# Halves of the chunk products beside the cross attention, and zeros for the unused ring rows by DMA

## The chip, the cores and the metric

The kernel runs on all 8 NeuronCores of one Trainium2 chip. Each core computes 128 of the 1024 tokens, with all keys and values of all three attentions made on every core again. The metric is the device time in microseconds of the slowest core; it was 499.8 us as the median of 3 runs (498.52 to 500.21).

## The reference

Two blocks of a transformer run one after the other over x (1024 tokens of width 128), with a context of 6404 rows of width 128. Cut to what matters:

```python
# block 0: 16 heads of width 8
h = layer_norm(x) * (1 + scale_msa) + shift_msa        # from silu(cond) @ ada_w
x = x + mha(h @ Wq, h @ Wk, h @ Wv) @ self_o_w * gate_msa      # "own": 1024 keys
q = layer_norm(x, norm2_g, norm2_b) @ q_w
k, v = split(context @ kv_w + kv_b)
x = x + mha(q, k, v) @ cross_o_w                               # "cross": 6404 keys
x = x + gelu(modulated(layer_norm(x)) @ mlp_w1) @ mlp_w2 * gate_mlp
# block 1
q  = ada_ln(x, cond) @ Wq
kv = ada_ln(context, cond) @ Wkv
x = x + mha(q, k, v) @ Wp                                      # "last": 6404 keys
```

## The kernel before

The three attentions (own, cross, last) are each an object with 8 pairs of heads. An attention goes batch by batch (`attend`): a batch is up to four tiles of 128 keys of one pair, so own has 2 batches per pair and 16 in all, cross and last have 13 per pair and 104 in all. For batch g TensorE computes the scores of batch g+1 (L1087), waits for ScalarE's exponentials of batch g (L622) and multiplies them by the values (`sum_values`, L1107). The softmax's maximum per query and head is found ahead: an event (`event`) is a product of queries by 512 keys (L1070) whose maximum VectorE takes (L806), or a turn that puts the finished maxima into three rows of the queries. Events run some chunks ahead of the batches (`events_upto`), own 5, the others 8, so the first score of maxima of a pair comes long before its batches.

Keys are split into three bf16 parts and stored to DRAM by chunks of 512 rows: ScalarE copies the product out twice (`keys_out`, L566, and `first_part_out`, L574), then VectorE (L771 to L773) or GpSimd (L515 to L519) makes the other parts. A ring of 4 SBUF buffers `ring` (names keys) holds the keys of a pair: per half of the partitions 3 rows of ones and 48 rows of key parts, 51 of 64 rows (`ROWS_USED`); the other 13 rows are unused, but the first two pairs of cross and last are multiplied with 128 rows against padded queries, so these rows have to hold zeros there. GpSimd clears all four buffers ahead of the first attention: 8 memsets each (`PIECES`, L503). SyncE loads the rows of ones (`load_ones`, L404) only when a buffer is cleared.

Three orders are written out by hand. SyncE's queue: the stores of the own chunks (L371), a context load, ones and keys of own pairs 0 to 3 (L388), the last context load (L348), the late weights (L414), two blocks of nat (L364), then the keys of own pairs 4 to 7, each after the scores of the pair that held its buffer, then the cross keys. GpSimd's queue: own roots, ones of the values, the clearings, then for each cross chunk the split of those beside an attention and the store (L527). And the plan `BESIDE`, which puts steps into batches: chunks 7 to 12 of cross are made beside the own attention, chunks 2 to 12 of last beside the cross attention, one chunk each 8 batches (`STEP`). For chunk k of these, at g = 8k: row statistics on VectorE in batches g to g+3, their end in g+4, the turn of its rows in g+11 (L973), its keys product in g+13 (L991), the part of it that ScalarE copies last in g+14, its values product, four matmuls, in g+17 (L1001). ScalarE takes these steps one batch behind in cross. Keys and values of a chunk beside go through one PSUM bank.

The first chunks are projected ahead of the own attention. VectorE splits the two own chunks, then the token queries (L786 to L789), and TensorE places the queries (L1032) before it projects the next chunk.

## Time and profile before

| | |
|---|---|
| median of 3 runs | 499.8 us |
| the profiled execution | 498.4 us |
| its span on the slowest cores (1 and 6) | 496.6 us |
| spans of the other cores | 486.5 us (core 4), the rest 491.8 to 493.9 us |
| TensorE, weight loads | 435.5 us (88%), 207.6 us (42%) |
| VectorE | 363.0 us (73%) |
| ScalarE | 304.7 us (61%) |
| GpSimd | 125.0 us (25%) |
| chain that ended last | PE 61%, DVE 27%, issue 4%, ACT 4%, POOL 2%, DMA 2% |

The page and the timelines are those of core 1 unless another core is named; all times are microseconds from the first instruction of the core. A share of busy time is a mean over stages: the head (to about 50 us), the own attention (to about 105), the cross attention (to about 308) and the last one (from about 345) have different limits. In timelines, the bracket behind an instruction is the idle time of its engine before it and what ended it; "issue" means that the engine waited for nothing that the profile shows, which may be a DMA.

### The profile page before, as it was taken

To read this page: it belongs to the slowest core of one execution; us is meant where nothing else is said; L and a number is where in the kernel's file an instruction comes from. 1 tells how busy PE (TensorE), PEld (TensorE's weight loads), DVE (VectorE), ACT (ScalarE), POOL (GpSimd) and SP (SyncE) were. 2 spreads that over 40 slices of the span, in tenths; PEclk is the share of its full clock that TensorE was granted. 3 is DMA by queue.
4 is the path that set the end of the run, shared out by engine and by line. 5 is a ranking of instruction groups with operands and counts; after the bars stand their busy time and mean duration, and the time that the engine had idled before them with its cause. 6 is when DMAs were issued, how large, how long until landed. Compare 5 with 4: busy or idle time off the path is not lost.

```text
span 496.6 us, 11481 instructions; the slowest of 8 cores (486.5 to 496.6 us)
## 1 busy us (share of the span) xinstructions
PE 435.5 (88%) x4644; PEld 207.6 (42%) x4644; DVE 363.0 (73%) x870; ACT 304.7 (61%) x385; POOL 125.0 (25%) x172
## 2 busy tenths in 40 slices
PE   5767699878999999999999898887999999999885
PEld 5455254334434444444444443432344444444432
DVE  5768758727999888888888700397999999999801
ACT  1627156633447878787877788222467777677684
POOL 3933054570422434444444321000000000000000
PEclk9879569999999999999999989997999999999989
DMA  7358954994305564828111106993052562400000
GB/s 199 114 155 172 230 132 110 167 218 81 106 2 89 89 119 88 128 83 141 33 44 34 34 33 95 137 140 46 1 83 47 74 98 44 62 2 3 1 1 7
DMA packets 16685, 42.72 MB, mean 86 GB/s; under 512 B 3756, under 2 KB 10032, under 8 KB 14944
## 3 DMA queue, kind: packets, MB, share of 16 engines
q1 hardware_dynamic: 15224, 37.06, 39.8%
q0 software_dynamic: 1408, 4.92, 3.6%
q8 instruction: 37, 0.61, 0.6%
q14 instruction: 16, 0.13, 0.1%
HBM read 31.28 MB, written 10.69 MB: 85 GB/s over the span
## 4 chain that ended last, share of the span: by engine, by line
PE 61%; DVE 27%; issue 4%; ACT 4%; POOL 2%; DMA 2%; SPq 0%; POOLq 0%; DVEq 0%; ACTq 0%
PE ps L1107 20%; DVE max_part L806 18%; PE ps L1070 16%; PE ps L1087 10%; PE ps L991 5%; PE ps L1001 4%; ACT probs L622 2%; DVE kp L772 2%; PE ps L973 2%; DMA w<-in_w 2%; PE ps L1118 1%; DVE kp L773 1%; DVE kr L771 1%; PE ps L1032 1%; PE ps L1008 1%
## 5 line engine op out<-in xcount | busy, mean ns | idle before, releaser
L806 DVE TENSOR_REDUCE max_part<-ps 128x1 f32<-128x512 f32 (+2 forms) x422 | 279.4, 698 | 44.8 <-PE ps L1070 41.4
L622 ACT ACTIVATE probs<-ps 128x1024 f32<-128x1024 f32 (+1 forms) x224 | 224.7, 1009 | 104.1 <-PE ps L1087 103.2
L1107 PE MATMUL ps<-probs,last_values 128*17 128x256 f32 x816 | 67.0, 395 | 2.2 <-ACT probs L622 1.6
L1107 PE MATMUL ps<-probs,cross_values 128*17 128x256 f32 x816 | 65.7, 387 | 1.4 <-ACT probs L622 1.3
L1087 PE MATMUL ps<-cross_queries,keys 51*128 51x128 bf16 x816 | 62.4, 220 | 0.2 <-DVE cross_queries L800 0.2
L1070 PE MATMUL ps<-keys,last_queries 51*128 51x512 bf16 (+1 forms) x156 | 57.3, 377 | 2.1 <-DVE max_part L806 2.0
L1070 PE MATMUL ps<-keys,cross_queries 51*128 51x512 bf16 (+1 forms) x156 | 53.9, 375 | 5.8 <-DVE max_part L806 2.3
L1087 PE MATMUL ps<-last_queries,keys 51*128 51x128 bf16 x816 | 54.0, 221 | 0.5 <-DVE last_queries L800 0.5
L471 POOL TENSOR_TENSOR rstd<-mv,minus_half 128x4 f32<-128x4 f32 (+2 forms) x19 | 17.3, 912 | 106.7 <-DVE mv L726 106.7
L1087 PEld LDWEIGHTS ps<-cross_queries,keys 51*128 51x128 bf16 x816 | 38.3, 94 | 10.6 <-issue 8.9
L1087 PEld LDWEIGHTS ps<-last_queries,keys 51*128 51x128 bf16 x816 | 36.4, 95 | 12.8 <-issue 9.8
L1070 PE MATMUL ps<-keys,padded_queries 128*128 128x512 bf16 (+1 forms) x104 | 35.9, 391 | 5.5 <-DVE max_part L806 3.1
L858 DVE TENSOR_REDUCE num<-ps 128x16 f32<-128x64 f32 x24 | 4.2, 215 | 48.4 <-PE ps L1118 48.4
L515 POOL TENSOR_TENSOR kr<-kf,kp 128x512 f32<-128x512 f32 (+1 forms) x19 | 21.0, 1104 | 60.6 <-ACT kp L574 60.6
L1070 PEld LDWEIGHTS ps<-keys,cross_queries 51*128 51x128 bf16 x156 | 14.5, 93 | 46.0 <-issue 23.6
L566 ACT ACTIVATE kf<-ps,cols 128x512 f32<-128x512 f32 (+1 forms) x28 | 18.9, 674 | 21.0 <-PE ps L991 19.2
L1070 PEld LDWEIGHTS ps<-keys,last_queries 51*128 51x128 bf16 x156 | 14.5, 93 | 39.6 <-DVE max_part L806 32.8
L1008 PE MATMUL ps<-place,ident 128*128 128x512 bf16 x94 | 26.0, 381 | 1.2 <-DVE max_part L806 0.7
L1107 PEld LDWEIGHTS ps<-probs,last_values 128*17 128x17 f32 x816 | 14.0, 96 | 24.1 <-issue 17.2
L1107 PEld LDWEIGHTS ps<-probs,cross_values 128*17 128x17 f32 x816 | 14.0, 95 | 22.4 <-issue 12.9
L519 POOL TENSOR_TENSOR kp<-kr,kp 128x512 bf16<-128x512 f32 (+1 forms) x19 | 21.0, 1105 | 1.5
L1070 PEld LDWEIGHTS ps<-keys,padded_queries 128*128 128x128 bf16 x104 | 9.6, 97 | 27.9 <-DVE max_part L806 19.5
(140 smaller groups left out, 478.8 us busy)
## 6 DMA issues: line engine op xcount, KB each, us to landing
keys<-last_k_parts SPq DMA_DIRECT2D x48, 200.1 KB, 9.1
keys<-cross_k_parts SPq DMA_DIRECT2D x24, 200.1 KB, 7.2
cross_k_parts<-kp POOLq DMA_DIRECT2D x12, 384.0 KB, 10.7
last_k_parts<-kp SPq DMA_DIRECT2D x12, 384.0 KB, 2.9
keys<-cross_k_parts SPq DMA_DIRECT2D x24, 160.0 KB, 12.5
nat<-in_ctx SPq DMA_DIRECT2D x12, 256.0 KB, 2.9
keys<-own_k_parts SPq DMA_DIRECT2D x48, 32.0 KB, 3.8
last_values<-in_ctx_t SPq DMA_DIRECT2D x1, 1024.0 KB, 7.9
```

Of the source, the lines that this page charges most:

```text
L471: nc.gpsimd.tensor_tensor(rstd[:, slot, 0:tiles], mv[:, slot, 0:tiles, 1], minus_half[:, 0:tiles], ALU.pow).then_inc(sem("roots"), 1)
L515: nc.gpsimd.tensor_tensor(kr[:, i, r], kf[:, i, r], parts(0), ALU.subtract).then_inc(sem("pool_split"), 1)
L519: nc.gpsimd.tensor_tensor(parts(2), kr[:, i, r], parts(1), ALU.subtract).then_inc(split_done(c)[0], 1)
L566: nc.scalar.activation(kf[:, c.index % 2, 0:c.rows], ps[:, banks(c)[1], 0:c.rows], ACT.Identity, bias=KEYS[c.at.name][1])
L622: nc.scalar.activation(probs[:, g % 2, :, 0:n, :].rearrange("p s t q -> p s (t q)"), src, ACT.Exp, scale=SCALE).then_inc(sem(f"{at.name}_e ...
L806: nc.vector.tensor_reduce(max_part[:, p % 2, half, k:k + 1], src.rearrange("p b n -> p (b n)"), AX_X, ALU.max).then_inc(sem(f"{at.name}_ma ...
L991: nc.tensor.matmul(ps[:, banks(c)[1], 0:c.rows], KEYS[c.at.name][0], source(c)[:, 0:c.rows], start=True, stop=True).then_inc(sem("keyed"), 1)
L1001: last = nc.tensor.matmul(ps[0:r, banks(c)[2], t * P:(t + 1) * P], source(c)[:, t * P:t * P + r], VALUES[c.at.name], start=True, stop=True)
L1008: nc.tensor.matmul(ps[:, M_BANK + 1, :], ident16[:, :], place[:, 0:2, 0:2, :].rearrange("p s j r -> p s (j r)"), start=True, stop=True)
L1070: last = nc.tensor.matmul(ps[:, bank + k, 0:width], q, ring[n % SLOTS][rows, at.ring_at + c0:at.ring_at + c0 + width], start=True, stop=True)
L1087: last = nc.tensor.matmul(ps[:, S_BANK + 2 * (g % 2) + half, n * P:(n + 1) * P], keys[rows_of(half), at.ring_at + t * P:at.ring_at + (t + ...
L1107: last = nc.tensor.matmul(ps[32 * n:32 * n + VW, O_BANK, 0:2 * P], values[at.name][:, t, p, :], probs[:, g % 2, :, n, :], start=(t < TILES ...
```

## The change

It does two things. The 32 memsets of the ring go, and with them the wait in `load_ones`. In their place SyncE issues 8 DMAs of zeros, one for the 13 unused rows of each half of each buffer, columns 0 to 6404, from a new DRAM input of 13 x 3202 f32 words; they stand behind the nat loads of the first two chunks of last and ahead of own pair 4. The first score of the cross attention waits for them. The columns behind 6404 are cleared by GpSimd later, as before.

The products of the chunks made beside the cross attention come in two halves. Keys: the first 256 rows in batch g+13, the rest in g+14, one matmul each. Values: two tiles in g+16 and two in g+17. ScalarE's `keys_out` belongs to the second half and moves with it to g+14, where `first_part_out` is. The batches of finish stay as they were (g = 2 modulo 8). The own attention's plan is unchanged.

```diff
@@ -59,11 +59,10 @@
 CUT = 10 * CHUNK
 HEAD = 2
 HEAD_AT = 4
-PIECES = 8
 PADDED = 2
 IDLE = {"finish": 1, "heads": 4, "heads_t": 1, "turn": 8, "queries": 2, "place": 5, "first": 3, "maxima": 2}
 
-STEP, TURN_AT, KEYS_AT, VALUES_AT = 8, 11, 13, 17
+STEP, TURN_AT, KEYS_AT, VALUES_AT = 8, 11, 13, 16
 TOKEN_SLOT = 2
 CTX_LOADS = [0, 2, 5, 9, 13]
 
@@ -186,12 +185,14 @@
             BESIDE["cross"][g + t].append(("row_statistics", c, t))
         BESIDE["cross"][g + TILES].append(("statistics", c, 0))
         BESIDE["cross"][g + TURN_AT].append(("turn", c, 0))
-        BESIDE["cross"][g + KEYS_AT].append(("keys", c, 0))
+        BESIDE["cross"][g + KEYS_AT].append(("first keys", c, 0))
+        BESIDE["cross"][g + KEYS_AT + 1].append(("keys", c, 1))
         BESIDE["cross"][g + KEYS_AT + 1].append(("part", c, 0))
-        BESIDE["cross"][g + VALUES_AT].append(("values", c, 0))
+        BESIDE["cross"][g + VALUES_AT].append(("first values", c, 0))
+        BESIDE["cross"][g + VALUES_AT + 1].append(("values", c, 1))
     for k in range(FINISHES):
         g = finish_from(CROSS, k)
-        g += -(g - VALUES_AT - 1) % STEP
+        g += -(g - VALUES_AT - 2) % STEP
         BESIDE["cross"][g].append(("finish", k, 0))
         BESIDE["last"][finish_from(LAST, k)].append(("finish", k, 0))
 
@@ -399,7 +400,6 @@
             load_ctx_t(2)
 
             def load_ones(i):
-                sp.wait_ge(sem("rows_cleared"), 1 + (i + 1) * PIECES)
                 for half in range(2):
                     sp.dma_start(ring[i][HALF * half:HALF * half + PARTS, :].bitcast(F32), a["ones"]
                                  ).then_inc(sem(f"ones_loaded{i}"), 16)
@@ -414,6 +414,9 @@
             sp.dma_start(w[:, W_EARLY:, :], a["w"][:, W_EARLY:, :]).then_inc(sem("w_loaded"), 16)
             for c in chunks["last"][:HEAD]:
                 load_nat(c)
+            for r in ring:
+                for first in (ROWS_USED, HALF + ROWS_USED):
+                    sp.dma_start(r[first:first + HALF - ROWS_USED, 0:CTX].bitcast(F32), a["zeros"]).then_inc(sem("rows_zeroed"), 16)
             for p in range(SLOTS, PAIRS):
                 load_pair(OWN, p)
 
@@ -497,13 +500,7 @@
             pool.wait_ge(sem("own_q_normed"), 1)
             ones_and_zeros(pool, OWN, 4)
             nc.gpsimd.memset(padded[:, :, :].bitcast(F32), 0.0).then_inc(sem("rows_cleared"), 1)
-            wide_cols = CTX_TILES * P // PIECES
-            for i, r in enumerate(ring):
-                for k in range(PIECES):
-                    nc.gpsimd.memset(r[:, k * wide_cols:(k + 1) * wide_cols].bitcast(F32), 0.0
-                                     ).then_inc(sem("rows_cleared"), 1)
-                if i == 0:
-                    ones_and_zeros(pool, CROSS, 4)
+            ones_and_zeros(pool, CROSS, 4)
             step = 0
 
             def split(c):
@@ -977,7 +974,7 @@
             def source(c):
                 return h_t[:, c.index % 2, :] if c.normed else ctx_t[:, c.first:c.first + c.rows]
 
-            def project_keys(c):
+            def project_keys(c, parts=(0, 1)):
                 if c.normed:
                     pe.wait_ge(sem("h_t_ready"), normed_before(c) + 1)
                 else:
@@ -988,19 +985,25 @@
                 if c.index >= 2 and not c.beside:
 
                     pe.wait_ge(sem("keys_out"), c.index - 1)
-                nc.tensor.matmul(ps[:, banks(c)[1], 0:c.rows], KEYS[c.at.name][0], source(c)[:, 0:c.rows],
-                                 start=True, stop=True).then_inc(sem("keyed"), 1)
-
-            def project_values(c):
-                if c.beside:
+                first = 0 if 0 in parts else min(2 * P, c.rows)
+                end = c.rows if 1 in parts else min(2 * P, c.rows)
+                product = nc.tensor.matmul(ps[:, banks(c)[1], first:end], KEYS[c.at.name][0], source(c)[:, first:end],
+                                           start=True, stop=True)
+                if 1 in parts:
+                    product.then_inc(sem("keyed"), 1)
+
+            def project_values(c, parts=(0, 1)):
+                if c.beside and 0 in parts:
 
                     pe.wait_ge(sem("keys_out"), c.index + 1)
-                elif c.index >= 2:
+                elif c.index >= 2 and not c.beside:
                     pe.wait_ge(sem("values_out"), c.index - 1)
                 for t, r in enumerate(c.tiles):
-                    last = nc.tensor.matmul(ps[0:r, banks(c)[2], t * P:(t + 1) * P], source(c)[:, t * P:t * P + r],
-                                            VALUES[c.at.name], start=True, stop=True)
-                last.then_inc(sem("valued"), 1)
+                    if t // 2 in parts:
+                        last = nc.tensor.matmul(ps[0:r, banks(c)[2], t * P:(t + 1) * P], source(c)[:, t * P:t * P + r],
+                                                VALUES[c.at.name], start=True, stop=True)
+                if 1 in parts:
+                    last.then_inc(sem("valued"), 1)
 
             def keep_busy(at, where):
 
@@ -1062,6 +1065,7 @@
                     pe.wait_ge(sem(f"{at.name}_q_placed"), 1 + PLACED.index(next(g for g in PLACED if p in g)))
                     if at is CROSS and p == 0:
                         pe.wait_ge(sem("pads_zeroed"), SLOTS)
+                        pe.wait_ge(sem("rows_zeroed"), 16 * 2 * SLOTS)
                 for k, c in enumerate(chunks):
                     c0, width = c * CHUNK, at.chunk_width(c)
                     rows, q = rows_of(half), queries[at.name][rows_of(half), p, :]
@@ -1170,10 +1174,14 @@
                             finished = c + 1
                         elif what == "turn":
                             turn_rows(c)
+                        elif what == "first keys":
+                            project_keys(c, (0,))
                         elif what == "keys":
-                            project_keys(c)
+                            project_keys(c, (1,) if at is CROSS else (0, 1))
+                        elif what == "first values":
+                            project_values(c, (0,))
                         elif what == "values":
-                            project_values(c)
+                            project_values(c, (1,) if at is CROSS else (0, 1))
                             made = c.index + 1
                     events(at.events_upto(g))
                     sum_values(at, g)
@@ -1285,7 +1293,7 @@
     x, context = v["x"][0], v["ctx_1024"][0]
     whole = CTX // P * P
     shared = {
-        "x_all": x.reshape(-1, P, P).transpose(1, 0, 2), "w": w, "cols": cols, "rows": rows, "place": place, "ones": ones, "ctx_t": context.T,
+        "zeros": np.zeros((HALF - ROWS_USED, CTX // 2), np.float32), "x_all": x.reshape(-1, P, P).transpose(1, 0, 2), "w": w, "cols": cols, "rows": rows, "place": place, "ones": ones, "ctx_t": context.T,
         "ctx": context[:whole].reshape(-1, P, P).transpose(1, 0, 2), "ctx_rest": context[whole:],
     }
     shared = {n: np.ascontiguousarray(s) for n, s in shared.items()}
```

## Rows read from the trace of the kernel before

**Rows 1.** Chain that ended last, core 1: start us, us, what.

```profile
19.45 8.63 DVE kp L772
```

**Rows 2.** Timeline of GpSimd, core 1: start us, us, instruction, shapes, count.

```profile
18.70 9.10 POOL L503 MEMSET keys<- 128x408 f32 x24
```

**Rows 3.** Timeline of VectorE, core 1.

```profile
17.66 0.43 DVE L772 CAST kp<-kr 128x512 bf16<-128x512 f32 x1
...
29.36 0.29 DVE L789 TENSOR_TENSOR qp<-qr,qp 128x128 bf16<-128x128 f32 x1
```

**Rows 4.** Timeline of VectorE, core 4.

```profile
18.00 0.68 DVE L772 CAST kp<-kr 128x512 bf16<-128x512 f32 x1
...
20.29 0.29 DVE L789 TENSOR_TENSOR qp<-qr,qp 128x128 bf16<-128x128 f32 x1
...
22.07 0.69 DVE L773 TENSOR_TENSOR kp<-kr,kp 128x512 bf16<-128x512 f32 x1
```

**Rows 5.** Line 1185 on cores 4, 1, 3: ns, first to last start us.

```profile
L1185 PE MATMUL ps<-ident,heads x3: 327/327/328, 96.8 to 482.9; 128*128 128x128 f32 x3
...
L1185 PE MATMUL ps<-ident,heads x3: 328/329/329, 105.3 to 493.0; 128*128 128x128 f32 x3
...
L1185 PE MATMUL ps<-ident,heads x3: 328/328/328, 101.1 to 488.2; 128*128 128x128 f32 x3
```

**Rows 6.** Timeline of TensorE, core 4; in brackets the idle time before.

```profile
51.53 0.68 PE L1087 MATMUL ps<-own_queries,keys 51*128 51x128 bf16 x8
...
62.10 0.58 PE L1070 MATMUL ps<-keys,own_queries 51*128 51x512 bf16 x1 [3.38 <-issue]
```

**Rows 7.** Timeline of SyncE's DMA issues, core 4.

```profile
37.27 0.60 SPq L414 DMA_DIRECT2D w<-in_w  x1
37.91 1.50 SPq L364 DMA_DIRECT2D nat<-in_ctx  x2
```

**Rows 8.** DMA issues, core 4: count, KB each, median us to landing.

```profile
w<-in_w SPq DMA_DIRECT2D x1, 960.0 KB, 21.0
```

**Rows 9.** Stretches of core 4: busy us by engine, PEclk, DMA share, GB/s.

```profile
20.00:30.00 10.00, 9.45 (x74) 7.45 (x74) 6.58 (x15) 7.46 (x14) 9.34 (x21) 1.00 0.71 223
...
50.00:60.00 10.00, 8.52 (x76) 4.30 (x75) 6.64 (x22) 7.27 (x11) 6.39 (x7) 0.91 0.93 186
...
44.00:48.00 4.00, 3.63 (x22) 1.71 (x22) 3.70 (x11) 0.86 (x1) 0.00 (x0) 0.50 0.95 293
```

**Rows 10.** Timeline of GpSimd, core 4.

```profile
27.50 1.83 POOL L527 DMA_DIRECT2D cross_k_parts<-kp  x2
```

**Rows 11.** Timeline of TensorE beside the cross attention, core 1.

```profile
162.58 0.63 PE L1107 MATMUL ps<-probs,cross_values 128*17 128x256 f32 x8
...
163.83 0.63 PE L1107 MATMUL ps<-probs,cross_values 128*17 128x256 f32 x8
```

**Rows 12.** Chain that ended last in the cross stage, core 1.

```profile
158.62 1.05 PE ps L991 x2
...
165.31 1.09 PE ps L1001 x8
...
278.22 0.65 PE ps L973 x4
```

**Rows 13.** Line 991, 150 to 160 us, core 1: ns, first to last start.

```profile
L991 PEld LDWEIGHTS ps<-h_t,w x2: 186/188/189, 158.5 to 158.7; 128*128 128x128 f32 x2
```

**Rows 14.** Timeline of VectorE beside the cross attention, core 1.

```profile
167.31 1.29 DVE L806 TENSOR_REDUCE max_part<-ps 128x1 f32<-128x512 f32 x2 [0.87 <-PE ps L1070]
...
174.00 0.69 DVE L806 TENSOR_REDUCE max_part<-ps 128x1 f32<-128x512 f32 x1 [0.72 <-PE ps L1070]
```

**Rows 15.** Waits, 158 to 285 us, core 1: us in all, times, longest.

```profile
DVE max_part L806 <- PE ps L1070: 16.7, 30, 1.0
```

**Rows 16.** Timeline of ScalarE beside the cross attention, core 1.

```profile
159.71 0.69 ACT L566 ACTIVATE kf<-ps,cols 128x512 f32<-128x512 f32 x1
...
282.62 0.69 ACT L566 ACTIVATE kf<-ps,cols 128x512 f32<-128x512 f32 x1
```

## The prediction

> **What bounds the kernel now.** I read the spans of the cores first, then the chain that ended last, then the two stretches the change touches, as timelines. The slowest cores (1 and 6, 496.6 us, the page's span) set the time, and core 4 is done at 486.5 (the table of spans). The profiled execution took 498.4 us, 1.8 above the span of its slowest core and 1.4 below the median of 499.8; I work on the span and add the difference to the median.
>
> In the head of the kernel one piece of the chain stands out: a cast of VectorE that takes 8.63 us [rows 1]. The same cast took 0.43 us one chunk earlier [rows 3]. It starts while GpSimd begins 24 clearings of the ring, 9.10 us in one run [rows 2], and ends with them. Behind it stand the query split of the first attention, TensorE's placing of the queries, and so everything. On core 4 the same cast took 0.68 us beside the same clearings, and the query split began its last step at 20.29 us, against 29.36 on core 1 [rows 3, 4]. So core 4 shows what the head does without the stall. Its own attention ended (first transpose of the heads) at 96.8 us, against 105.3 on core 1 and 101.1 on core 3; from there to the third such transpose it is 386.1, 387.7 and 387.1 us [rows 5]. Whatever the first attention gains or loses is thus carried to the end unchanged.
>
> But core 4 was 9.1 us ahead at 29 us and of that kept 8.5 against core 1 and only 4.3 against core 3. The profile says where it lost: TensorE stood 3.38 us ahead of a score of the maxima at 62.10 [rows 6]. Counting the events of the plan, this is the first of pair 4, whose keys SyncE may load only after the scores of pair 0 (done about 52.2, [rows 6]). On the same queue ahead of it lie the last context load, the late weights (issued 37.27) and two blocks of nat (37.91) [rows 7]. The weights took 21.0 us to land [rows 8], until 58.3, and the DMA engines were 93% busy from 50 to 60 [rows 9]. Pair 4 waited for a backlog, not for scores.
>
> **Part one: the clearings go.** 32 memsets leave GpSimd. Their own time (24 of them 9.10 us, [rows 2]) hides nowhere that matters; what counts is the cast. 8.63 - 0.43 = 8.2 us leave the chain on seven cores, all with a cast of this length; core 4 gains the 0.25 us of its cast and up to 1 us in the ones around. GpSimd's stores of the first two chunks, which on core 4 queued behind the clearings until 27.50 [rows 10], go out as soon as the chunks are split; the first was split there at 22.8 [rows 4]. The wait of load_ones for the clearings also goes; the store of the second own chunk, ahead of it on SyncE, was the later one on seven cores, so this alone is worth nothing.
>
> The Trainium skill (SBUF — State Buffer, section "SBUF: two separate sides") says that VectorE in its two-port modes and GpSimd take one port pair as an exclusive lock, held for a whole instruction. By that rule the cast would wait for one clearing, about 0.4 us, and the change would be worth under 1 us here; the trace disagrees in size on seven cores, where the cast waited for some 22 clearings in a row, and agrees in kind.
>
> **Part two: eight DMAs of zeros.** Each is 13 rows of 12,808 bytes, 166.5 KB; 1.33 MB in all. They stand on SyncE behind the two nat loads and ahead of pair 4. SyncE's issue time for them (0.4 to 0.6 us each, as its neighbours [rows 7]) ends well before pair 4 may be issued. Their transfer isn't hidden: they enter the very backlog that already made core 4 wait. No row shows this DMA. The fastest stretch of large loads gave 293 GB/s at 95% busy, the whole of 50 to 60 us 186 GB/s [rows 9]. That is 1.33 MB / 293 = 4.5 us to 1.33 / 186 = 7.2 us. I take 5.5, nearer the fast end, as the rows are long like those of the context and the weights. Against it stands the earlier store of the first chunks: from 20 to 30 us the engines were only 71% busy, so 2.9 us of room [rows 9], and one 384 KB store fits. I take 1.5 us off (0 to 2.5).
>
> The Trainium skill (DMA: Bandwidth & Descriptors, section "Why a DMA increments its semaphore by 16 and not by 1") says that a DMA is spread over the largest number of engines up to 16 that divides its slowest dimension, so 13 here. By that the three others stay idle in each and 5.5 would be 5.5 x 16 / 13 = 6.8 us; no row before shows a DMA of 13 rows.
>
> The sum for a core without the cast's stall: the first score of pair 4 at 62.1 - 1.5 + 5.5 = 66.1. The slowest starters are later: on core 1 the last step of the query split began at 29.36 [rows 3] and would begin at 21.2, 0.9 after core 4's 20.29 [rows 4]; for cores that start a little later than core 1 I take 1.1. So the own attention ends at 96.8 + 1.1 - 1.5 + 5.5 = 101.9, and 0.5 for the spread of the granted clock behind the stall (TensorE is at half clock for some us after it; core 4 shows one such stretch): 102.4, against 105.3 now. **Gain 2.9 us**, not 8.2: 5.3 of the 8.2 and more come back as a wait for pair 4, about 7 us instead of none on core 1 (range: 96.8 + 0 - 2.5 + 4.5 = 98.8, gain 6.5; 96.8 + 1.1 + 0 + 7.2 + 2 = 107.1, loss 1.8).
>
> The new wait for rows_zeroed stands before the first score of the cross attention, some 40 us after the DMAs have landed: nothing.
>
> **Part three: halves beside the cross attention.** A normal batch costs TensorE 1.25 us when nothing holds it (the sums at 162.58 and 163.83 [rows 11]), and VectorE 1.3 us for two maxima, plus the row statistics in four batches of eight. In the chain the values product of a chunk takes 1.09 us, its keys product 1.05, the turn of its rows 0.65 [rows 12]. VectorE lacks a score for 0.87 us after the values product and for 0.72 after the keys product [rows 14]. From 158 to 285 us it lacks scores 30 times, 16.7 us in all [rows 15]. From the keys copy of one chunk to that of the ninth after it, eight batches take (282.62 - 159.71) / 9 = 13.66 us [rows 16]. TensorE's own need is 8 x 1.25 + 1.09 + 1.05 + 0.65 = 12.8, and the second key product brings two more weight loads of 0.19 us [rows 13], one of which the matmuls before it may hide. So even perfect smoothing frees 0.7 us per chunk, over 10 chunks 7 us. Halving frees less: a burst of 1.09 minus the slack of about 0.2 gave 0.87; a half of 0.55 gives 0.3, but the next half comes before TensorE has caught up and gives 0.4. For values this is 0.7 for 0.87, and as they now fall in two batches with statistics, where VectorE is slower, 0.5. For keys 0.65 for 0.72. That is about 0.45 per chunk, part of which the added load takes back; I take **0.3 x 10 = 3 us** (from -2.1, only one added load for each of 11 chunks, to 7).
>
> One thing speaks against it. keys_out moves by a batch and now stands in ScalarE's queue directly with first_part_out, 0.69 us each [rows 16], between two exps. Behind them waits the next exp, and for that TensorE's sum. The first values product, which waits for the same first_part_out, falls into just this gap and fills it with 0.55 us. So the two cover each other; without this cover 0.6 us would be lost per chunk.
>
> Split and stores follow first_part_out, which stays in its batch; finish stays in its batch as well. The last chunks run beside a tail in which VectorE has no maxima left, worth nothing.
>
> **Sum.** 2.9 + 3.0 = 5.9 us: span 490.7, median 499.8 - 5.9 = 493.9.
>
> **The rivals.** (a) The zeros are hidden: the backlog is drained when pair 4 comes, as earlier stores and 293 GB/s leave room. Then only core 4's present wait is left: its 96.8 plus 1.1 is 97.9, gain 7.4; with part three 10.4, 489.4 us. Against it: core 4 waits 3.38 us without any zeros. (b) Part three brings nothing or costs 2.1, because TensorE is the bound in this stretch and ScalarE's pair of copies starves it: 499.8 - 2.9 + 0 to 2.1 = 496.9 to 499.0. For it: about 13.0 of 13.66 us are TensorE's. (c) All of the bursts vanish: 7 us, with 2.9 gives 489.9. (d) Slower: the zeros run far below the large loads, as each touches few rows. It takes place in the same queue ahead of pair 4. Parts one and two together give a loss from a transfer time of 5.5 + 2.9 = 8.4 us on (159 GB/s), and with part three's 3 us the whole change from 11.4 us on (117 GB/s); at half the 50-to-60 rate, 93 GB/s, it is 14.3 us, 5.9 lost, and with part three's 3 gained 502.7. (e) The cast's 8.63 us have another cause than the clearings; on core 4 both overlapped without it. Then the head stays as it is, the zeros drain during the stall, and only part three counts: 496.8. Against it: the cast ends within 0.3 us of the last clearing.
>
> **How the numbers follow.** Forecast 0.60, (a) 0.14, (b) 0.12, (c) 0.05, (d) 0.06, (e) 0.03. Predicted 493.9. The forecast's own ends: gains of 1 to 9.5. The range leaves out (d) and the best corner: 488.5 to 499.0. The measurement can tell about 0.3%, 1.5 us. Faster by more: the forecast but for a corner (0.57), (a), (c), and over half of (b): 0.83; slower: (d) mostly and a corner of the forecast: 0.07; the same: 0.10.
>
> **What would show it.** Cast of the second own chunk at 0.43 on all cores; the query split's last step at about 21; GpSimd's first store at about 23. A wait of TensorE of 6 to 8 us ahead of the first score of pair 4, at 65 to 68 us, on all eight cores, with half clock behind it; the first heads transpose of the slowest core at 101 to 104. If that wait is under 4 us, (a) holds. In the cross stage a period of 13.2 to 13.5 us, VectorE's waits behind values below 0.5 us; ScalarE's two copies side by side and no wait of TensorE over 0.3 us there. The forecast falls if the zeros take over 8.4 us or the period doesn't move.

## The result and the profile after

The changed kernel takes 503.6 us (median of 6 runs, 502.1 to 504.5) against 500.0 us for the kernel before beside it (6 runs, 497.2 to 504.0): ratio 1.010, 95% interval 1.007 to 1.013. It is about 1% slower, where 493.9 was forecast (the two medians alone give 1.007). The profiled execution took 502.64 us, the span of its slowest core (core 3) is 500.8. In some runs of a kernel the cores of a die show a lower granted clock and the time is some per cent longer; such runs are left out of the times below, which leaves two of the kernel before (498.8 and 500.8 us) in the first group of experiments.

VectorE's timeline on core 3 answers to [rows 3] (start us, us, engine, line, operation):

```profile
19.02 0.43 DVE L769 CAST kp<-kr 128x512 bf16<-128x512 f32 x1
...
20.73 0.29 DVE L786 TENSOR_TENSOR qp<-qr,qp 128x128 bf16<-128x128 f32 x1
```

GpSimd's timeline there, to [rows 2] and [rows 10]:

```profile
24.14 0.98 POOL L524 DMA_DIRECT2D cross_k_parts<-kp  x1 [8.98 <-DVE kp L770]
```

So the head is what was forecast: the cast of the second own chunk is at 0.43 us, on all eight cores, the query split begins its last step at 20.73 on core 3 instead of 29.36 on core 1 before, the first store leaves at 24.1. Yet the own attention ends later than before. The transpose of the heads on cores 3, 4 and 1, to [rows 5]:

```profile
L1193 PE MATMUL ps<-ident,heads x3: 327/327/328, 109.2 to 496.9; 128*128 128x128 f32 x3
...
L1193 PE MATMUL ps<-ident,heads x3: 328/328/332, 105.7 to 493.1; 128*128 128x128 f32 x3
...
L1193 PE MATMUL ps<-ident,heads x3: 327/328/328, 106.5 to 492.6; 128*128 128x128 f32 x3
```

Core 4, which had no stall to lose, goes from 96.8 to 105.7. The slowest goes from 105.4 (before, core 6; core 1 had 105.3) to 109.5 (core 5). From the own end to the third transpose it is 387.7 us on core 3 and 386.6 in the median of the cores (before 387.5). Almost the whole loss lies ahead of 110 us.

Where, is in the chain that ended last, core 3 (start us, us, what):

```profile
36.49 15.13 DMA keys<-own_k_parts
51.71 0.58 PE ps L1074
...
64.30 10.41 issue
74.71 0.58 PE ps L1074
```

and in TensorE's timeline: the first score of own pair 2 and that of pair 4 on core 3, and that of pair 4 on core 4, to [rows 6]:

```profile
51.71 0.58 PE L1074 MATMUL ps<-keys,own_queries 51*128 51x512 bf16 x1 [4.66 <-DMA keys<-own_k_parts]
74.71 0.58 PE L1074 MATMUL ps<-keys,own_queries 51*128 51x512 bf16 x1 [10.41 <-issue]
...
70.19 0.58 PE L1074 MATMUL ps<-keys,own_queries 51*128 51x512 bf16 x1 [11.80 <-issue]
```

The wait for pair 4 is on all eight cores, 7.75 to 11.80 us long, and ends at 69.6 to 75.0 us. "Issue" means that no releaser was found; what TensorE needs there are the keys of pair 4, and the landings show it: on each of the eight cores the last of the six loads of pair 4 lands 0.09 us before the score. On core 3 that is 18.8 us after its issue at 55.8 (SyncE's loads of `keys`, 53 to 57 us):

```profile
DMA to landing us min/median/max: 5.9/12.8/18.8
```

A second wait stands near 50 us on five cores (2, 3, 5, 6, 7), 3.6 to 5.9 us, for the keys of pair 2. SyncE's queue on core 3 shows both, to [rows 7]:

```profile
36.98 0.86 SPq L404 DMA_DIRECT2D keys<-in_ones  x2
37.88 2.72 SPq L389 DMA_DIRECT2D keys<-own_k_parts  x6
40.64 0.42 SPq L349 DMA_DIRECT2D last_values<-in_ctx_t  x1
41.11 0.43 SPq L414 DMA_DIRECT2D w<-in_w  x1
41.59 1.03 SPq L365 DMA_DIRECT2D nat<-in_ctx  x2
42.66 3.88 SPq L419 DMA_DIRECT2D keys<-in_zeros  x8
53.59 2.63 SPq L389 DMA_DIRECT2D keys<-own_k_parts  x6
```

Pair 4 (the last row) is issued at 53.59 and its first score runs at 74.71, 21.1 us later. On core 4 before it was issued at 47.88 and ran at 62.10, 14.2 later; SyncE's queue there, where the row counts all four late pairs:

```profile
47.88 26.64 SPq L388 DMA_DIRECT2D keys<-own_k_parts  x24
```

The late weights landed 25.1 us after their issue, to [rows 8]:

```profile
w<-in_w SPq DMA_DIRECT2D x1, 960.0 KB, 25.1
```

and the DMA engines are full from 44 to 48 and from 50 to 60 us, at 165 and 236 GB/s, where core 4 before moved 293 from 44 to 48. Stretches of core 3 (busy us by engine, PEclk, DMA share, GB/s), to [rows 9]:

```profile
44.00:48.00 4.00, 1.83 (x4) 0.35 (x4) 3.17 (x7) 0.00 (x0) 0.00 (x0) 0.50 1.04 165
50.00:60.00 10.00, 8.29 (x64) 4.08 (x65) 4.62 (x13) 4.30 (x6) 2.90 (x3) 0.64 1.02 236
```

Beside the cross attention the halves do part of what they were to do. VectorE's timeline on core 3, to [rows 14]: behind a half of the keys (the first two rows) it lacks a score for about 0.3 us instead of 0.72, behind this first half of the values (the last row) for 0.69 instead of 0.87, and now behind each half.

```profile
178.54 0.69 DVE L803 TENSOR_REDUCE max_part<-ps 128x1 f32<-128x512 f32 x1 [0.30 <-PE ps L1074]
...
180.27 0.69 DVE L803 TENSOR_REDUCE max_part<-ps 128x1 f32<-128x512 f32 x1 [0.32 <-PE ps L1074]
...
182.87 0.69 DVE L803 TENSOR_REDUCE max_part<-ps 128x1 f32<-128x512 f32 x1 [0.69 <-PE ps L1074]
```

Its waits from 161 to 288 us (us in all, times, longest) are more in number and in all than the 16.7 us before, to [rows 15]:

```profile
DVE max_part L803 <- PE ps L1074: 18.2, 43, 2.4
```

The period, by the copies of the keys on ScalarE, isn't one number. Read from one copy to the next it is the same to 0.05 us on every core in all but the third and sixth periods:

```
period          1     2      3            4     5     6            7     8     9
before, core 1  13.41 14.05  13.34        14.32 13.38 13.41        13.92 13.75 13.33
before, others  same  same   13.35-14.45  same  same  13.41-13.98  same  same  same
after, core 3   13.05 14.13  16.03        13.32 13.58 13.60        13.26 13.09 13.64
after, others   same  same   15.42-16.25  same  same  13.41-14.72  same  same  same
```

### The profile page after: what moved, and what is told of

It is laid out like the page before. It is cut to its first block, busy times and chain, and to the rows that moved or that the text cites. A ratio compares the mean times of both kernels' runs of the same rounds, so it can differ in the third digit from the quotient of the medians.

```text
span 500.8 us, 11502 instructions; the slowest of 8 cores (495.5 to 500.8 us)
## 1 busy us (share of the span) xinstructions
PE 432.6 (86%) x4666; PEld 208.2 (42%) x4666; DVE 355.3 (71%) x870; ACT 302.4 (60%) x385; POOL 112.7 (23%) x140
## 4 chain that ended last, share of the span: by engine, by line
PE 60%; DVE 20%; issue 6%; DMA 5%; ACT 3%; SPq 2%; POOL 2%; POOLq 0%; DVEq 0%; ACTq 0%
PE ps L1111 20%; DVE max_part L803 16%; PE ps L1074 15%; PE ps L1091 10%; PE ps L990 5%; PE ps L1003 4%; DMA keys<-own_k_parts 3%; ACT probs L619 2%; PE ps L970 2%; SPq L389 2%; DMA w<-in_w 1%; PE ps L1011 1%; PE ps L1122 1%; DMA own_k_parts<-kp 1%; PE ps L1048 1%
## 5 line engine op out<-in xcount | busy, mean ns | idle before, releaser
L1091 PE MATMUL ps<-cross_queries,keys 51*128 51x128 bf16 x816 | 59.7, 218 | 0.2 <-DVE cross_queries L797 0.2
L1074 PE MATMUL ps<-keys,cross_queries 51*128 51x512 bf16 (+1 forms) x156 | 52.1, 374 | 4.6 <-DVE max_part L803 1.8
L855 DVE TENSOR_REDUCE num<-ps 128x16 f32<-128x64 f32 x24 | 4.1, 213 | 45.8 <-PE ps L1122 45.8
L1074 PE MATMUL ps<-keys,own_queries 51*128 51x512 bf16 x32 | 13.3, 461 | 20.5 <-issue 10.4
L563 ACT ACTIVATE kf<-ps,cols 128x512 f32<-128x512 f32 (+1 forms) x28 | 18.8, 671 | 19.8 <-PE ps L990 18.0
L1011 PE MATMUL ps<-place,ident 128*128 128x512 bf16 x94 | 27.4, 398 | 1.2 <-DVE max_part L803 0.7
## 6 DMA issues: line engine op xcount, KB each, us to landing
cross_k_parts<-kp POOLq DMA_DIRECT2D x12, 384.0 KB, 12.7
last_k_parts<-kp SPq DMA_DIRECT2D x12, 384.0 KB, 3.1
keys<-cross_k_parts SPq DMA_DIRECT2D x24, 160.0 KB, 10.7
```

Source lines behind the costliest of these rows:

```text
L563: nc.scalar.activation(kf[:, c.index % 2, 0:c.rows], ps[:, banks(c)[1], 0:c.rows], ACT.Identity, bias=KEYS[c.at.name][1])
L1011: nc.tensor.matmul(ps[:, M_BANK + 1, :], ident16[:, :], place[:, 0:2, 0:2, :].rearrange("p s j r -> p s (j r)"), start=True, stop=True)
L1074: last = nc.tensor.matmul(ps[:, bank + k, 0:width], q, ring[n % SLOTS][rows, at.ring_at + c0:at.ring_at + c0 + width], start=True, stop=True)
L1091: last = nc.tensor.matmul(ps[:, S_BANK + 2 * (g % 2) + half, n * P:(n + 1) * P], keys[rows_of(half), at.ring_at + t * P:at.ring_at + (t + ...
```

## The experiments

The questions: what the zeros cost, and whether by their amount or their place; what the halves are worth alone; whether the cast's 8.6 us come from clearings that follow each other without a gap. The kernels were run in two groups, each on one chip: the first four are one group, the others the second. In the first group the ratios to the kernel before have wide intervals, and they lie 1.0 to 1.8% below what the medians give against its two runs (by these "zeros without the halves" is 1.012 and "zeros behind the last own pair" 0.990). So they are given, but nothing here rests on them; kernels of that group are compared with each other. "Whole" in what follows is with undivided products. In the edits, "..." stands for code left out.

**Zeros without the halves.** Parts one and two alone: the halves of the change undone.

```diff
-STEP, TURN_AT, KEYS_AT, VALUES_AT = 8, 11, 13, 16
+STEP, TURN_AT, KEYS_AT, VALUES_AT = 8, 11, 13, 17
-BESIDE["cross"][g + KEYS_AT].append(("first keys", c, 0))
-BESIDE["cross"][g + KEYS_AT + 1].append(("keys", c, 1))
+BESIDE["cross"][g + KEYS_AT].append(("keys", c, 0))
 ...
```

> The kernel before with parts one and two alone: no clearings, eight DMAs of zeros ahead of own pair 4, whole products beside the cross attention. Theory A (the zeros in the DMA backlog are the whole loss): TensorE waits 8 to 12 us ahead of the first score of pair 4, the own attention ends on the slowest core at about 109 against 105.3 before, the time is 3 to 4 us above before (ratio 1.006 to 1.008). Theory B (the halves and the one stall of TensorE inside a sum near 197 us cost the time): the ratio is below 1.002 and all of the loss shows in the run with the halves alone.

505.6 us (502.6 to 505.9), ratio 1.002 [0.993, 1.011]; by the medians 5.8 us above the kernel before, where 3 to 4 had been expected. The own attention ends at 101.8 to 112.3 us, all eight cores wait 8.2 to 12.4 us for pair 4 (its first score at 67.8 to 73.5), two also wait for pair 2. The loss of the change is in parts one and two, and part three neither makes it nor makes it good: from the own end to the third transpose the median of the cores is 387.2 us here and 386.6 with the halves.

The wait costs more than its length. On core 0, the slowest here, the granted clock is 0.50 in every stretch of 5 us from 65 to 100 us, behind a wait of 10.82 us that ends at 69.2; one of them (the clock is the third number from the end):

```profile
85.00:90.00 5.00, 5.00 (x25) 2.18 (x24) 2.30 (x8) 2.45 (x4) 2.10 (x3) 0.50 1.04 152
```

From the first score of pair 4 to the own end this core took 43.1 us, the others of this kernel 33.9 to 40.7; the seven cores before that didn't wait for pair 4 took 32.05 to 32.06, core 4 before 34.7.

**Halves without the zeros.** The clearings stay on GpSimd, and with them the wait in `load_ones`; no zeros by DMA; part three as in the change.

```diff
-for r in ring:
-    for first in (ROWS_USED, HALF + ROWS_USED):
-        sp.dma_start(r[first:...], a["zeros"]).then_inc(sem("rows_zeroed"), 16)
+for i, r in enumerate(ring):
+    for k in range(PIECES):
+        nc.gpsimd.memset(r[:, ...], 0.0).then_inc(sem("rows_cleared"), 1)
 ...
```

> The kernel before with part three alone: clearings as before, products in halves beside the cross attention. Theory A: the head is that of before (cast of 8.6 us, own attention ending at 101 to 105), the period of eight batches is 13.5 us against 13.66, and the time is within 1 us of before (ratio 0.998 to 1.002); a stall of TensorE of 1.2 to 2 us inside one sum takes back what the period gives. Theory B: ratio 1.006 or more. My forecast had 3 us gained here (0.994).

Inconclusive as a time: ratio 0.986 [0.956, 1.015], from 497.7 and 504.4 us, of which only the first has a granted clock of 0.95 or more on all cores. Its profile tells more. Six cores (all but 2 and 3) have a granted clock of 0.954 to 0.969, and from the own end to the third transpose these take 384.3 to 386.5 us, median 386.2, against 387.5 before: 1.3 us for the halves. On cores 1 and 6 the cast took 0.68 us beside the same clearings; these two had no wait for pair 4 over 0.6 us either, ended the own attention at 91.4 and 91.3 us and have spans of 481.7 and 481.2, the shortest of the profiled run, 9 to 13 us below the four others of the six. On core 3 the cast began just as early, 0.47 us after the start of the clearings, and was held all the same:

```profile
17.99 8.92 DVE L774 CAST kp<-kr 128x512 bf16<-128x512 f32 x1
```

**Zeros behind the last own pair.** As the first, but the eight DMAs are issued after the loads of own pairs 4 to 7, where nothing of the own attention queues behind them.

```diff
-for r in ring:
-    for first in (ROWS_USED, HALF + ROWS_USED):
-        sp.dma_start(..., a["zeros"])...
 for p in range(SLOTS, PAIRS):
     load_pair(OWN, p)
+for r in ring:
+    for first in (ROWS_USED, HALF + ROWS_USED):
+        sp.dma_start(..., a["zeros"])...
```

> As zeros_only, but the eight DMAs of zeros are issued behind the loads of own pairs 4 to 7. Theory A: their 1.33 MB leave the backlog ahead of pair 4, TensorE's wait there falls from about 10 us to 3 to 6 us, the own attention ends at 101 to 104 on the slowest core, and the time is 1 to 4 us below before (ratio 0.992 to 0.998). Rival C (the backlog comes from pulling the whole head 8 us forward, so that stores, context and weights meet; the zeros add little): the wait stays at 8 us or more and the ratio is above 1.002.

494.9 us (494.3 to 495.2), ratio 0.973 [0.965, 0.981], and 10.7 us less than with the zeros in the change's place, same group, same bytes; by the medians 4.9 us below the kernel before, where 1 to 4 had been expected. The own attention ends at 90.4 to 101.3 us, in the median of the cores at 96.7 instead of 107.1. On core 3 the first score of pair 4:

```profile
63.52 0.58 PE L1072 MATMUL ps<-keys,own_queries 51*128 51x512 bf16 x1 [3.05 <-issue]
```

against, with the zeros ahead of it:

```profile
70.19 0.58 PE L1072 MATMUL ps<-keys,own_queries 51*128 51x512 bf16 x1 [9.00 <-issue]
```

Pair 4 was issued at 48.60 and 48.56 in these two, so on this core 6.7 us lie between the scores by the zeros alone; it is the core where the two kernels differ least, see the table below. Four cores still wait 3.1 to 4.0 us for pair 2: that wait doesn't come from the zeros.

**Half of the zeros.** Only two of the four buffers get zeros, 0.67 MB; the rest of the ring is left as it is, so this kernel leaves part of the change's work out.

```diff
-for r in ring:
+for r in ring[:PADDED]:
-pe.wait_ge(sem("rows_zeroed"), 16 * 2 * SLOTS)
+pe.wait_ge(sem("rows_zeroed"), 16 * 2 * PADDED)
```

> As zeros_only, but only buffers 0 and 1 get zeros (the padded queries read no others): four DMAs, 0.67 MB, at the same place. Theory A: half of the difference between zeros_only and late_zeros_whole is gained, so the ratio lies midway (about 1.000 to 1.003) and TensorE's wait for pair 4 is 2.5 to 3 us shorter than in zeros_only. Rival C: no difference from zeros_only beyond 1 us.

502.5 us (498.8 to 504.7), ratio 0.988 [0.976, 0.999]. It lies between the two, nearer to all zeros: 3.1 of the 10.7 us are gained. Its waits lie between as well (2.5 to 8.5 us, first score of pair 4 at 64.7 to 70.2), and so does its own end, at 102.7 in the median of the cores, 4.4 of the 10.4 us earlier. Behind that, 1.9 us go again (389.1 against 387.2 us to the third transpose); seven of its cores have the stop of TensorE that the account of part three below speaks of.

The price of the zeros, from the issue of pair 4 by SyncE to the landing of the last of its six loads:

```
issue of pair 4 to its landing, us          least  median  most  cores
before (core 4, the core without stall)            14.1          1
no zeros ahead, whole (late)                10.5   12.0    14.8  8
half of the zeros ahead (0.67 MB)           15.9   17.4    19.3  8
all zeros ahead, whole (1.33 MB)            20.7   21.3    23.9  8
no zeros ahead, the change (late)            9.1   12.9    15.8  8
all zeros ahead, the change (1.33 MB)       19.6   20.9    22.6  8
```

The cost is about in proportion to the bytes: 5.3 us for four DMAs, 8.0 (the change) to 9.2 (whole) for eight, 1.0 to 1.3 us each. 1.33 MB / 9.2 us is 145 GB/s. If the cores with and without a wait for pair 2 are compared apart, all zeros cost 9.6 and 8.2 us. A table of only those cores that waited for pair 4 would give 7 us; but without zeros ahead these are only three cores, all with loads slower than the median.

**The change with the zeros behind the last own pair.** Same edit on the changed kernel, halves in.

> The changed kernel (halves included) with the zeros issued behind the loads of own pairs 4 to 7. Against late_zeros_whole it adds part three. Theory A: part three is worth 0.5 to 1 us: from the end of the own attention to the end a core takes 386.5 us against 387.3, and the time is 0 to 1.5 us below that of late_zeros_whole. My forecast had 3 us. The pause of TensorE of 1.2 us inside one sum near 190 us appears here and not in late_zeros_whole.

492.1 us (490.4 to 493.6), ratio 0.985 [0.977, 0.992]; own end at 91.6 to 99.5. From there to the third transpose it is 384.0 to 388.7 us, median 386.0; the medians of the two whole kernels with late zeros are 387.5 and 387.6. The halves give 1.5 us by this, 0.9 by the change against the kernel before, 1.3 by the halves without the zeros and 0.6 by the change against the zeros without the halves; the cores of one kernel differ by 1.6 us and more. The times of the two (492.1 and 494.9) are of different groups and can't be set against each other. I had expected the stop of TensorE of over 1 us (see below, part three) here and not with whole products. It is here on seven cores, 0.64 to 1.46 us, but with whole products and late zeros it stands on cores 1 and 6 too, 0.87 and 1.36 us. On core 4 the third period came without it, 195.86 - 181.68 = 14.18 us:

```profile
181.68 0.68 ACT L563 ACTIVATE kf<-ps,cols 128x512 f32<-128x512 f32 x1
195.86 0.68 ACT L563 ACTIVATE kf<-ps,cols 128x512 f32<-128x512 f32 x1
```

**Ones early.** As "zeros behind the last own pair", and the eight DMAs of ones, which were interleaved with the loads of the own keys, go out at 7.5 to 10.6 us, right behind `wide`.

```diff
+for i in range(SLOTS):
+    load_ones(i)
 ...
-load_ones(0)
 wait_keys(OWN)
 for p in range(SLOTS):
-    if p:
-        load_ones(p)
     load_pair(OWN, p)
```

> As late_zeros_whole, but the eight DMAs of ones (3 rows of 13 KB each) are issued at 7 us, right behind the load of wide, instead of one pair ahead of each own pair. Theory D (the ones, three rows each, hold up the own pairs behind them on SyncE's queue): TensorE's wait of 3 to 5 us near 50 us, for the keys of own pair 2, goes on all cores, SyncE reaches the last context load 3 us sooner, and the own attention ends 2 to 4 us earlier than in late_zeros_whole. Rival E (that wait comes from the stores and the context load sharing the engines): the wait near 50 us stays.

488.9 us (487.9 to 491.3), ratio 0.980 [0.974, 0.987]: the shortest time of all kernels run, and 3.3 us below the change with late zeros, which is in the same group. The own attention ends at 90.3 to 96.2. The wait for pair 2 is gone on all cores, and of the waits for pair 4 one of 2.27 us is left:

```profile
61.84 0.58 PE L1071 MATMUL ps<-keys,own_queries 51*128 51x512 bf16 x1 [2.27 <-issue]
```

SyncE loads own pairs 0 to 3 and then the last context block without the ones in between (the context load begins at 38.08 on core 3, with late zeros alone at 41.09):

```profile
24.56 13.48 SPq L394 DMA_DIRECT2D keys<-own_k_parts  x24
38.08 0.62 SPq L347 DMA_DIRECT2D last_values<-in_ctx_t  x1
```

Against late zeros alone the slowest own end moves from 101.3 to 96.2, the median of the cores from 96.7 to 92.7. The keys of pair 2 land at 36.5 to 45.8 us instead of 39.0 to 51.1, and those of pair 4 9.2 us after their issue (median) instead of 12.0. So the wait for pair 2 belongs to the order of the queue ahead of it, in which six DMAs of 38 KB stand between the pairs. How many cores have it varies: with late zeros four of eight in the whole kernel and one of eight in the change, here none.

**Zeros early.** As the last, but the zeros stand right behind the ones too, from 11 us on, before anything of the own attention.

> As early_ones_whole, but the eight DMAs of zeros too are issued at about 11 us instead of behind own pair 7. The DMA engines of the changed kernel are idle from about 14 to 19 us. Theory A: 1.33 MB at 140 GB/s, the price seen between late_zeros_whole and zeros_only, is 9.5 us, of which some 5 fit into the idle stretch; the rest delays the stores of the own keys and the second context load, so the time lies 0 to 4 us above early_ones_whole. If the zeros delay nothing, they equal early_ones_whole.

501.6 us (500.9 to 504.2, 10 runs), ratio 1.006 [1.003, 1.009]: 12.8 us slower than with the same eight DMAs behind the last own pair, where 0 to 4 had been expected. SyncE's queue on core 2, and the chain:

```profile
11.09 5.39 SPq L368 DMA_DIRECT2D keys<-in_zeros  x8
19.00 2.18 SPq L380 DMA_DIRECT2D own_k_parts<-kp  x2
21.21 0.48 SPq L347 DMA_DIRECT2D last_values<-in_ctx_t  x1
42.94 11.32 SPq L397 DMA_DIRECT2D keys<-own_k_parts  x24
```

```profile
21.21 24.04 DMA last_values<-in_ctx_t
```

Count, KB each, median us to landing, the same core:

```profile
last_values<-in_ctx_t SPq DMA_DIRECT2D x1, 1024.0 KB, 24.0
...
own_k_parts<-kp SPq DMA_DIRECT2D x2, 384.0 KB, 21.8
```

Without the zeros ahead (ones early) these took 6.5 and 5.2 us. TensorE stands still for 13.12 us, until 45.30, for the context; the own loads wait until 42.94 for the stores. There is then no wait for pair 4 left, but the own attention ends at 102.1 to 108.6, about as with the zeros at the change's place. Neither of the two places tried in the first 50 us is free.

**Clearings with gaps.** The kernel before, and GpSimd waits after each clearing until it is done before it begins the next.

```diff
 nc.gpsimd.memset(r[:, k * wide_cols:...], 0.0).then_inc(sem("rows_cleared"), 1)
+pool.wait_ge(sem("rows_cleared"), 2 + i * PIECES + k)
```

> The kernel before with one thing added: GpSimd waits for each clearing of the ring to end before it starts the next (32 waits). No zeros, no halves. Theory F (the cast is held only because GpSimd's clearings follow one another without a gap): the cast takes 0.4 to 1 us on all eight cores, as on core 4 of the run before, the own attention ends at 96 to 101 us and the time is that of late_zeros_whole, 494 to 496. Rival G (the cast and the clearings exclude one another whatever lies between them): it still takes 8 us or more and the time is that of before.

499.4 us (496.2 to 502.2), ratio 1.000 [0.997, 1.005]. The cast is at 0.80 to 1.30 us on all eight cores; on core 0:

```profile
17.66 1.30 DVE L773 CAST kp<-kr 128x512 bf16<-128x512 f32 x1
```

```profile
18.19 12.54 POOL L503 MEMSET keys<- 128x408 f32 x24
31.03 2.50 POOL L528 DMA_DIRECT2D cross_k_parts<-kp  x3 [0.31 <-POOL keys L503]
```

So the 8.6 us need clearings without a gap between them: the same 24 clearings, 0.14 us further apart (12.54 against 9.10 us), let the cast through. One difference beside the gaps remains: the cast begins 0.03 or 0.53 us ahead of the 24 clearings here, 0.47 to 0.76 us behind their start before. But it ends after the second of them has begun, and the query split's cast (L789), which begins well inside the 24, takes 0.42 us on core 1. And yet the time doesn't move, where 494 to 496 had been expected. The own attention ends at 98.2 to 103.4, with waits of 3.2 to 5.3 us before pair 0's first scores (2.4 to 2.9 in the kernel before), and all eight cores wait for pair 4, 2.5 to 7.4 us; its keys land 15.0 to 18.1 us after their issue, more than with late zeros (10.5 to 14.8), without a byte of zeros. On core 5:

```profile
67.46 0.58 PE L1071 MATMUL ps<-keys,own_queries 51*128 51x512 bf16 x1 [4.80 <-issue]
```

A stall of 8 us was taken out without a byte added, and the transfers took most of it back: 2.0 us of the slowest own end (105.4 to 103.4) were kept, and nothing that the time shows. Why the transfers are slower here than with late zeros, no run settles.

## Why the prediction was wrong

**Part one** came as forecast: cast at 0.43, the split at 20.73 (21.2 forecast), the first store at 24.1 (about 23). That only part of the 8.2 us would be kept was in it as well, and that the backlog ahead of pair 4 would be the next wait, on all cores.

**Part two is the step that failed**: the transfer of the zeros was sized too small, and a wait for pair 2 was not in the sum. By the forecast's terms the first score of pair 4 on the slowest core is at 62.1 + 1.1 - 1.5 + 5.5 = 67.2, its own end at 102.4. Core 3 has 74.7 and 109.2.
- The transfer, 5.5 us: 8.0 to 9.2 (the table above). That is outside the bounds of 4.5 to 7.2 and about the 8.4 at which the forecast was to fall. The 13-row estimate by the Trainium skill (DMA: Bandwidth & Descriptors, section "Why a DMA increments its semaphore by 16 and not by 1") was 6.8 us, nearer than mine but low as well; no row here shows the engines one by one, so its reason isn't shown.
- The credit of 1.5 us for earlier stores can't be told apart from the transfer on core 3. Both together were to be 5.5 - 1.5 = 4.0 us; issue to first score is 21.1 us, on core 4 before 14.2, so it was 6.9: 2.9 more. With 8.0 to 9.2 for the transfer some credit remains; before there is only one core to measure it from, so its size stays open.
- The wait for pair 2, not in the sum at all: it holds TensorE up before the scores of pair 0, which pair 4's buffer waits for, are all done, and so delays the issue of pair 4. That is at 47.5 to 50.0 us on the three cores without the wait and at 51.8 to 54.3 on the five with it. On core 3 it came at 53.59, where core 4 before plus 1.1 gives 48.98: 4.6 us. The prediction had read pair 0's scores of core 4 as done at about 52.2; the issue at 47.88 shows that they were done by then. The sum doesn't use that reading, but it kept the date of the issue, which the wait moves, out of sight.

2.9 + 4.6 = 7.5 us, by which the score of pair 4 came late; behind it core 3 took 34.5 us to its own end, not 35.2. The difference at the own end is 6.8. The three cores without the wait for pair 2 end at 104.0 to 106.5, where the slowest core before has 105.4: with the transfer alone the change would have gained nothing at the own end either.

Of rival (d), the sign and the place were right, zeros in the queue ahead of pair 4. It put the break-even of the whole change at 11.4 us of transfer, 9.9 net of the credit, with part three's 3 us; it came as 6.9 net and 4.6 of a wait elsewhere, 11.5, and part three gave less. I had made the whole sum from core 4, the one core without stall, and had taken its queue for everyone's. It had no wait for pair 2 before, and has none after; five others have it once they come about as early as it does.

**Part three was mis-sized**: 3 us forecast, 0.6 to 1.5 measured by the four comparisons above, and on core 3 nothing, 387.7 as core 1 before. By the table of periods eight of nine periods sum to 107.7 us on core 3 instead of 109.6 on core 1 before, 13.46 a period, which is in the forecast's 13.2 to 13.5: 1.9 us gained there. The third period gives it back: 16.03 against 13.34 on core 1 before (14.45 on the worst). In it TensorE stops inside a sum:

```profile
198.58 0.61 PE L1111 MATMUL ps<-probs,cross_values 128*17 128x256 f32 x3 [1.25 <-issue]
```

and VectorE stands 2.40 us behind it. After, all eight cores have this stop at the same matmul, 0.64 to 1.46 us long; before, five cores had one of 0.60 to 0.87 us among the products of L1087. The halves don't make it. Counted in TensorE's products from the start of the kernel, it stands ahead of the same one in every kernel, whole or halved (1317 to 1323 come before it, fewer where the trace has fewer records), so it belongs to a place of TensorE's program; once the products are halved, other work of the plan stands there. Whole kernels have it too: three cores of the zeros without the halves (1.14 to 1.42 us, their third period 16.3 to 16.5), seven with half of the zeros. A second such place, 1813 to 1819 products from the start, lies in the sixth period, the other one that differs between cores (1.14 us on core 6 after, its period 14.71). Three cores with a granted clock of 0.95 or more ran halves without it, and their third period took 14.18 us (core 4 of the change with late zeros) and 14.87 and 14.93 (cores 4 and 1 of the halves without the zeros): 0.8 to 1.6 of the 2.7 us are there without the stop, and it adds the rest. What it waits for, the trace doesn't name, and no run settled it. The halves also cost TensorE more than the one added weight load: two halves of the keys product, and of the values product, start to next start, on core 3:

```profile
176.93 0.70 PE L990 MATMUL ps<-h_t,w 128*128 128x256 f32 x2
177.56 0.63 PE L1111 MATMUL ps<-probs,cross_values 128*17 128x256 f32 x8
...
181.80 0.71 PE L1003 MATMUL ps<-w,h_t 128*128 128x128 f32 x4
182.44 0.39 PE L1074 MATMUL ps<-keys,cross_queries 51*128 51x512 bf16 x1
```

0.63 and 0.64 us for a half, 1.26 and 1.28 for both, against 1.05 and 1.09 for the whole [rows 12]: 0.4 us per chunk, twice what was set down, and for the values, where no load was added, I had set down nothing. ScalarE's two copies side by side cost nothing that shows: in the third period TensorE stands still at this stop and, for 0.35 us, ahead of L1048, and nowhere else over 0.25 us. The stop itself breaks the forecast's "no wait of TensorE over 0.3 us there", and the 0.69 us of VectorE behind the first half of the values its "below 0.5 us".

**The total.** Profiled span 500.8 against 490.7 forecast, 10.1 more: 6.8 at the own end, 3.0 from there to the third transpose (387.7 against 384.7), 0.3 in the tail (3.9 against 3.6).

Of the other rivals, (a) falls with the waits of 7.75 to 11.80 us, (e) with the cast at 0.43 and by the clearings with gaps; (c) with part three at 0.6 to 1.5 us. (b) was right as to part three on core 3.

Not tried: ones early together with the halves and late zeros, which by the parts should be the best of all; the keys' and the values' halves each alone; the zeros in another shape than 13 long rows.

## What to carry to other kernels

A stall ahead of a saturated queue is partly paid for already: price its removal by when the next transfer can land, not by its length, and do so for every load in that queue, not only for the one that waits today on the fastest core. Moving a clearing from an engine to a DMA moves its bytes into a queue; put it behind the last load that somebody waits for soon, which here was worth 10.7 us for the same eight DMAs. When a core is the model for the others, check that the queue ahead of it is theirs too.

## What was not expected of the hardware

- A cast that began 0.76 us after the start of a run of 24 clearings was held to the end of the run, 8.62 us (seven cores before); one that began 0.47 us after it took 0.68 us, and the clearings 10.03 instead of 9.10 us (core 4 before, cores 1 and 6 of "halves without the zeros"), but on core 3 of "halves without the zeros" one at 0.47 us was held for 8.92 us. With 0.14 us between the clearings none was held over 1.3 us. The Trainium skill (SBUF — State Buffer, section "SBUF: two separate sides") has the ports' lock held for an instruction; the run with gaps agrees with that, the run without gaps held the cast over some 22 of them. What lets one cast through and holds another is open; the start alone doesn't decide it.
- The price of the same 1.33 MB depended on the place: 8.0 to 9.2 us ahead of pair 4 (166 to 145 GB/s), but 16.6 us ahead of the own stores and 17.5 ahead of the context load (21.8 against 5.2, and 24.0 against 6.5 us to landing), 80 and 76 GB/s. Why is open.
- Seven of the nine periods of the cross attention repeat to 0.05 us on nearly all cores of every kernel with the same products, so a change of 0.3 us in one of them can be read from a single profile, while the third, with its unexplained stop, differs by up to 3.6 us between the cores of one kernel.
- TensorE stops in every kernel at the same two places of its program (behind 1317 to 1323 and 1813 to 1819 of its products), on some cores and not on others, 0.3 to 1.46 us long, whatever work the plan has there. Why is open.
